# State-space decoder layer: two products of the output projection added before the matmul, and the value tiles of the attention issued at other places

### What does this kernel compute?

```python
h = dA_t * h + dBu_t                         # scan over time, per channel (512) and state (16)
y = jnp.einsum('lbdn,bln->bld', hs, Cp)      # sum over the 16 states
y = y + D_skip * u
y = y * _silu(gate)
return y @ W_out.T
...
x = _layernorm(x + state_space(x))           # x1 in the kernel
...
Q, K, V = query @ W_q.T, keys @ W_k.T, values @ W_v.T    # keys = values = ctx, 1601 rows
m = jnp.max(scores, axis=-1, keepdims=True)
e = jnp.exp(scores - m)
attn = e / (1.0 + jnp.sum(e, axis=-1, keepdims=True))
out = jnp.einsum('bhqk,bhkd->bhqd', attn, V)
```

### Which lines change?

VectorE adds the first halves (blocks 0 and 1) of the products of the last two states, 14 and 15, in place (`last_two`, one operation of 128x512), so that TensorE sends this pair of blocks through W_out once where it sent one for each state: for the states 14 and 15 there are 24 matmul entries where there were 32. Two value tiles (`V_SEAM`) are issued in the projection, ahead of the blocks that wait for that sum. Three tiles stand behind the projection as before, one behind the transposes as before, one new one behind the query matmuls, and the remaining six between the first maxima. ScalarE copies tiles 0 to 2 out ahead of the square root of the norm instead of behind it, and tiles 3 and 4 behind it.

```diff
--- before.py
+++ after.py
@@ -1067,7 +1067,7 @@
 
         names = ("own_delta", "own_du", "mult_done", "summed", "group_out", "h0_in", "h0_done",
                  "step_done", "start_set", "dbu_done", "scan_done", "hc_done", "y_done", "sum_zero", "place_loaded",
-                 "y_gated", "c_rows", "c_step", "c_gated", "prod_done", "proj_done", "x1T_in", "x1T_done", "q_in", "q_raw", "q_step",
+                 "y_gated", "c_rows", "c_step", "c_gated", "prod_done", "sum_done", "proj_done", "x1T_in", "x1T_done", "q_in", "q_raw", "q_step",
                  "first_in", "first_act", "first_dve", "v1_set", "mask_loaded", "v_loaded", "v_in", "v_out", "neg_loaded",
                  "a_done", "a_max", "m_step", "b_done", "p_done",
                  "pv_done", "x_out", "sums_in", "den_inv", "on_done", "o_done", "bias_step", "row_set", "x2_done", "x2T_in",
@@ -1108,7 +1108,7 @@
         X_LAST = 9
 
         LATE_Q = [1] + list(range(PER_G, U, PER_G))
-        V_GAP = (3, 4, 4)
+        V_SEAM, V_GAP = 2, (5, 6, 7)
         LATE_AFTER = {0: [13]}
 
         def pairs_of(q):
@@ -1331,13 +1331,15 @@
                 act.activation(rt[:, 0:1], keep["ident"][:, 0:1], ACT.Sqrt)
 
                 act.wait_ge(s["row_set"], 1)
+                for t in range(V_SEAM + 1):
+                    value_out(t)
                 norm.scalar(act, eps)
-                value_out(0)
-                value_out(1)
-                value_out(2)
+                for t in range(V_SEAM + 1, V_GAP[0]):
+                    value_out(t)
                 act.wait_ge(s["x1T_in"], 1)
                 act.copy(x1T[:, 0, :], t_ps[0][:, 0:CH]).then_inc(s["x1T_done"], 1)
-                value_out(3)
+                for t in range(V_GAP[0], V_GAP[1]):
+                    value_out(t)
                 for e in range(HP):
                     act.wait_ge(s["first_in"], e + 1)
                     act.mul(Qg[0][0:MAX0, e, :], first_ps[e][0:MAX0, 0:CH], float(HD) ** -0.5).then_inc(
@@ -1348,7 +1350,7 @@
                 for m in range(DK):
                     act.wait_ge(s["q_in"], m + 1)
                     act.mul(qraw[:, m, :], t_ps[m][:, 0:CH], float(HD) ** -0.5).then_inc(s["q_raw"], 1)
-                for t in range(4, KT):
+                for t in range(V_GAP[1], KT):
                     value_out(t)
 
                 for u in range(U):
@@ -1741,11 +1743,22 @@
                 states_of(len(GROUPS) - 1)
                 for k in range(1, DB):
                     out_part(y, k)
-                for i, n in enumerate(LAST):
-                    for k in range(DB):
-                        pe.wait_ge(s["prod_done"], 2 * i + k // 2 + 1)
-                        out_part(hC if i == 0 else h[:, n % HB, :, 1:], k, stop=(n == NS - 1 and k == DB - 1))
-                for t in range(V_GAP[0]):
+                one, two = (h[:, n % HB, :, 1:] for n in LAST[1:])
+                for k in range(DB):
+                    pe.wait_ge(s["prod_done"], k // 2 + 1)
+                    out_part(hC, k)
+                pe.wait_ge(s["prod_done"], 4)
+                for k in range(DB // 2, DB):
+                    out_part(one, k)
+                for t in range(V_SEAM):
+                    value_tile(t)
+                pe.wait_ge(s["sum_done"], 1)
+                for k in range(DB // 2):
+                    out_part(two, k)
+                pe.wait_ge(s["prod_done"], 6)
+                for k in range(DB // 2, DB):
+                    out_part(two, k, stop=(k == DB - 1))
+                for t in range(V_SEAM, V_GAP[0]):
                     value_tile(t)
                 pe.wait_ge(keep["x1_done"], LT)
                 for k in range(DK):
@@ -1816,6 +1829,13 @@
                         dve.wait_ge(s["y_done"], LAST[0] + 1)
                     out = hC[:, ds] if i == 0 else h[:, n % HB, ds, 1:]
                     dve.tensor_tensor(out, h[:, n % HB, ds, 1:], Cg[i][:, ds], ALU.mult).then_inc(s["prod_done"], 1)
+
+                def last_two():
+
+                    ds = slice(0, DB // 2)
+                    one, two = (h[:, n % HB, ds, 1:] for n in LAST[1:])
+                    dve.wait_ge(s["prod_done"], 5)
+                    dve.tensor_tensor(two, two, one, ALU.add).then_inc(s["sum_done"], 1)
 
                 def maximum(k, u, a):
 
@@ -1884,6 +1904,8 @@
                     for k in range(2):
                         own_scan(LAST[i], k)
                         gated(i, k)
+                        if (i, k) == (2, 0):
+                            last_two()
 
                 norm.vector(dve, lambda t: y_ps[t][:, 0:D], lambda t: x1[:, t, :], s["proj_done"], keep["x1_done"])
                 dve.wait_ge(s["x1T_in"], 2)
```

### What did one profiled run look like?

How to read it: one execution, slowest core, us unless ns; L and a number is a source line. 1 busy time by engine, 2 the same in 40 slices (tenths; PEclk the granted TensorE clock), 3 DMA queues, 4 the chain that set the end, 5 groups by cost and what they waited for, 6 DMA issues and landing times.

```text
span 435.7 us, 7262 instructions; the slowest of 8 cores (432.4 to 435.7 us)
## 1 busy us (share of the span) xinstructions
PE 395.3 (91%) x2733; PEld 246.2 (57%) x2733; DVE 366.3 (84%) x404; ACT 320.7 (74%) x477; POOL 174.1 (40%) x127
## 2 busy tenths in 40 slices
PE   3999979766699999999999999999999999999994
PEld 2544434524566666666666666658774555555573
DVE  1884999999988899999999999998388988887343
ACT  1558999989996979797979797960435677787443
POOL 0010069586778166666666666690030100000000
PEclk9999989987699999999999999999999999999999
DMA  6576300134070001010102010199428992000000
GB/s 171 141 190 231 90 0 0 61 82 79 6 153 7 2 1 50 2 50 0 50 2 49 2 50 2 68 182 140 75 66 128 137 215 59 2 2 2 0 2 27
DMA packets 23008, 28.03 MB, mean 64 GB/s; under 512 B 7938, under 2 KB 18531, under 8 KB 22564
## 3 DMA queue, kind: packets, MB, share of 16 engines
q1 hardware_dynamic: 21628, 26.57, 27.8%
q0 software_dynamic: 144, 0.82, 1.4%
q10 hardware_dynamic: 1200, 0.14, 0.2%
HBM read 23.41 MB, written 4.12 MB: 63 GB/s over the span
## 4 chain that ended last, share of the span: by engine, by line
PE 49%; DVE 19%; issue 15%; ACT 8%; DMA 4%; POOL 2%; DVEq 0%; SPq 0%; POOLq 0%; ACTq 0%
DVE weighted L1784 8%; PE tiled_ps L1487 8%; PE pv_ps L1628 6%; PE max_ps L1557 5%; PE exp_ps L1592 5%; PE sum_ps L1504 4%; PE in_ps L302 4%; PE out_ps L1525 3%; DVE h L1807 3%; PE v_ps L1538 2%; PE z_ps L346 2%; PE in_ps L312 2%; DMA w_in<-in_WinT 2%; DVE S L771 2%; DMA scratch_kd<-kpart 1%
## 5 line engine op out<-in xcount | busy, mean ns | idle before, releaser
L1784 DVE TENSOR_TENSOR weighted<-tiled_ps,duT 128x1024 f32<-128x1024 f32 x112 | 129.9, 1209 | 7.0 <-PE tiled_ps L1487 6.9
L1487 PEld LDWEIGHTS tiled_ps<-ident,decay 128*128 128x128 f32 x888 | 96.4, 141 | 49.0 <-ACT decay L1314 32.8
L1314 ACT ACTIVATE decay<-S,A 128x896 f32<-128x896 f32 x120 | 114.5, 1037 | 1.9 <-DVE duT L864 1.9
L1487 PE MATMUL tiled_ps<-ident,decay 128*128 128x128 f32 x888 | 110.6, 276 | 2.0 <-DVE duT L864 2.0
L1360 ACT ACTIVATE PT<-exp_ps 128x512 f32<-128x512 f32 (+1 forms) x104 | 56.3, 596 | 24.9 <-PE exp_ps L1592 24.5
L1822 DVE TENSOR_REDUCE half<-max_ps 128x1 f32<-128x802 f32 x64 | 61.3, 988 | 10.4 <-PE max_ps L1557 10.0
L1504 PE MATMUL sum_ps<-weighted,Bm 128*2 128x512 f32 x448 | 58.3, 592 | 4.4 <-DVE weighted L1784 4.4
L1404 POOL TENSOR_TENSOR hC<-h,C_spread 128x512 f32<-128x512 f32 x26 | 30.9, 1189 | 56.2 <-DVE h L1807 56.2
L1807 DVE TENSOR_TENSOR_SCAN h<-dA,dBu 128x514 f32<-128x514 f32 x32 | 44.4, 1389 | 1.0
L1393 POOL TENSOR_TENSOR dBu<-du_own,B_spread 128x1024 f32<-128x1024 f32 x16 | 38.2, 2393 | 1.7 <-DMA B_spread<-scratch_bcd 1.7
L1592 PE MATMUL exp_ps<-Qg,Kg 102*128 102x256 bf16 (+1 forms) x208 | 33.7, 273 | 0.7 <-DVE Qg L1836 0.7
(11 more groups left out here) (207 smaller groups left out, 573.0 us busy)
## 6 DMA issues: line engine op xcount, KB each, us to landing
Kg<-scratch_kd SPq DMA_DIRECT2D x24, 200.1 KB
scratch_kd<-kpart SPq DMA_DIRECT2D x6, 384.0 KB, 5.1
B_spread<-scratch_bcd SPq DMA_DIRECT2D x8, 256.0 KB, 4.0
xT<-in_xT_before SPq DMA_DIRECT2D x4, 451.0 KB, 9.2
C_spread<-scratch_bcd SPq DMA_DIRECT2D x7, 256.0 KB, 3.7
mask_first<-in_mask SPq DMA_DIRECT2D x1, 1601.0 KB, 13.0
ctx<-in_ctxT SPq DMA_DIRECT2D x3, 512.0 KB, 10.9
pos_all<-in_kpos SPq DMA_DIRECT2D x1, 800.5 KB, 8.4
```

Of the source, the lines that this page charges most:

```text
L1314: act.activation(E[:, q % EB, d, :], S[:, d, p * SW:(p + 1) * SW], ACT.Exp, scale=A[:, d, n:n + 1]).then_inc(s["exp_done"], 1)
L1487: mm = pe.transpose(tiled[p % TB][:, j, d * P:(d + 1) * P], E[:, (SPANS * n + b * SPANS // NB) % EB, d, at:at + P], keep["ident"][:])
L1784: dve.tensor_tensor(W[:, p % WB], tiled[p % TB][:], duT[:, 2 * i:2 * i + 2, :], ALU.mult).then_inc(s["mult_done"], 1)
```

### How fast was the old version?

| what | value |
|---|---|
| time, median of 3 runs | 437.71 us (437.62 to 438.16) |
| span of the profiled execution, slowest of 8 cores | 435.7 us (cores from 432.4) |
| busy: TensorE, VectorE, ScalarE, GpSimd | 91%, 84%, 74%, 40% |
| end of the state products' 32 matmul entries (core 0) | 307.06 us |
| first matmul of the first maximum (core 0) | 315.46 us |
| granted TensorE clock in each stretch from 292 to 340 us | 1.00 |

### What was expected?

TensorE was taken to bound the end of the projection, so the norm starts no earlier; 0.4 us lost at the root less 0.3 us won among the maxima gave no measurable change: 437.8 us, range 437.1 to 438.6 us.

### What happened to the run time?

Change in run time: +0.63%.

The changed kernel took 441.36 us in the median (from 440.09) and the kernel before 437.89 us; the ratio is 1.0063, with a 95% interval of 1.0041 to 1.0084. Timed a second time, it came to 1.0037 (1.0020 to 1.0055). The change makes the kernel slower, by some 1.6 to 2.8 us. Executions in which one die took longer at a lower clock are left out of all ratios and means, though not of the two medians.

What follows compares the result with a forecast made beforehand.

Steps and rivals of the forecast that it cites:

- The norm starts no earlier: End of the projection: 8 entries (1.7 us) out, two value tiles (1.7 us) in; VectorE's added 0.69 us fits its slack.
- The square root 0.4 us later: Gap of the norm: ScalarE copies the third tile first, moving the root from 307.84 to 308.25 us, first maximum 0.4 us later.
- 0.3 us back among the maxima: First maxima: a pair of maximum and tile costs 1.21 us, a maximum alone 0.92 us, so 0.3 us is won.
- The tile behind the query matmuls goes into idle time and is free: Ahead of the first maximum: the tile fits TensorE's 1.05 us of idle time and costs nothing.
- The sum puts the clock at nothing: The sum, 0.4 less 0.3 us, has no term for a lower TensorE clock behind the idle time before the rows of maxima.
- the slower end: Some 2 us idle ahead of the rows of maxima lowers TensorE's clock behind it: about 439.0 us; chance of slower 0.12.

### Why was the prediction wrong?

The forecast was no change (437.8 us, 0.4 us lost and 0.3 us won); the kernel took 441.36 us. Beside the later square root, which was foreseen, two causes make it slower, and both arise between the norm and the first exponentials: a value tile on the path to the first maximum, which costs 0.91 us, and a fall of TensorE's clock behind an idle gap of 2.77 us, which costs 1.3 us on six of eight cores in one profile and 1.0 to 2.6 us on all eight in another. Below, the seam is the stretch from the first matmul of y (the sum of the first states' products) through W_out to the first exponential's matmul, and the attention the one from there to the transposes of x2; the rows of maxima are the four matmuls ahead of the first exponential's.

**The norm starts no earlier: right.** The addition on VectorE takes 8 matmul entries out and the two tiles put 8 in. From the first matmul of y to the end of the projection it took 14.97 us before and 14.98 us after. What the first idea of the change saves, 1.7 us of TensorE, is spent at once on two tiles, which then are missing where they lay in VectorE's shadow.

**The square root 0.4 us later: right.** It moved from 15.75 to 16.14 us behind the first matmul of y, since ScalarE first copies a tile that is only then computed. With the copy behind the root, and the two other causes removed, it was 15.70 us. Of the 0.39 us, 0.06 us came back between the root and the transposes of x1.

**0.3 us back among the maxima: right.** From the first maximum to the rows of maxima it took 11.24 us before and 10.94 us after.

**The tile behind the query matmuls goes into idle time and is free: wrong.** This step read 1.05 us of idle time ahead of the first maximum from core 0 and took it for a property of the kernel. Cores 1 to 7 of the same execution have none; there the maximum follows the last query matmul at once. Core 1, kernel before:

```profile
310.66 1.89 PE L1766 MATMUL x1T_ps<-x1T,out_wq 128*128 128x256 f32 x8
312.39 0.51 PE L1557 MATMUL max_ps<-Kg,Qg 102*128 102x401 bf16 x2
...
313.02 0.42 DVE L1896 TENSOR_TENSOR Qg<-q_first,q_second 16x256 bf16<-16x256 f32 x1 [0.47 <-ACT q_second L1346]
```

The profile gives core 0's wait to VectorE's second operation on Qg. Core 1 shows that the first maximum doesn't need it: there it ends at 313.44 us, 1.05 us behind the start of the maximum. Core 0 waited for something else. The load of the small matrix negI, for which the kernel waits there, on core 0:

```profile
L1250 SPq DMA_DIRECT2D negI<-in_negI x1: 370/370/370, 297.3 to 297.3; - x1
...
DMA to landing us min/median/max: 17.7/17.7/17.7
```

It was issued at 297.3 us and landed 17.7 us later, at 315.0 us; the maximum started at 315.46 us. On cores 1 to 7 it landed between 309.4 and 313.6 us and held up nothing. So on seven cores the tile stands in the path: from the transposes of x1 to the first maximum it took 4.76 us before and 5.67 us with the tile, and with the tile moved behind the eighth maximum 4.81 to 4.85 us on four cores; on the four others the late load had taken its place as the last to end. On core 0 alone the changed kernel's seam is 0.27 us shorter: in that execution its load was in time, and the tile's 0.91 us stood where 1.21 us of waiting had been.

**The sum puts the clock at nothing: wrong.** The prediction named a fall of the clock as the way to lose, at about 1.2 us, but left it out of its sum: it estimated the gap at some 2 us and gave the slower end 12 in 100. The price was near (1.3 us on most cores); that it wouldn't come was the error, and the mean over the eight cores was 1.0 us in one profile and 1.6 us in the other. The gap is 2.77 us: all three tiles that had stood behind the seventh and the eighth maximum are gone, and the chain there is VectorE's (two reductions and five small operations). In the gap's wake the granted clock falls from 1.00 to 0.50. Three observations tie the fall to the gap. With five extra matmuls in it, and nothing else changed, 0.61 us stay idle, all eight cores keep a clock of 1.00, and the attention takes the 92.22 us of the kernel before; the mean span fell by 0.99 us. With the gap put into the kernel before by leaving out three tiles, the clock fell on all eight cores and the kernel became slower, ratio to the kernel before 1.0036 (1.0019 to 1.0053), though it did 2.6 us less of TensorE's work. The rest of the change alone doesn't bring the fall: the kernel with the gap filled holds all of it. The Trainium skill's page "TensorE: Matmul & The Clock Gate", section "What's actually happening", says that half rate is the default state and that activity releases it, with two levels only; on the levels the trace agrees, with 1.00 and 0.50 and shares between them only in stretches that hold both. The same section has the monitor run freely, not started by the kernel. That fits what the profiles show, one instruction stream with six cores losing 1.3 us in one execution and eight losing 1.0 to 2.6 us in another, but no run here shows the monitor itself.

**The sum.** 0.39 less 0.06 plus 0.91 less 0.30 us make the 0.94 us of the seam on seven cores; with core 0, which gained 0.27 us, the mean of the eight is 0.79 us. The clock adds 1.0 us (the mean of six cores at 1.3 and two at none) to 1.6 us (the mean of the second profile): about 1.8 to 2.4 us. The mean span of the eight cores rose by 1.82 us when the changed kernel was timed the second time. The ratios of the slowest core's time, 1.0063 and 1.0037, are 2.8 and 1.6 us. With only the gap filled the mean span was 1.21 us above that of the kernel before in the first round of runs (four executions, ratio 1.0048, 1.0027 to 1.0068) and 0.83 us in the second (eleven executions, ratio 1.0022, 1.0002 to 1.0043). With the tile moved as well it was 0.08 us above (ratio 1.0013, 0.9995 to 1.0030), and with the root put ahead of the copy as well 0.24 us below (ratio 1.0005, 0.9987 to 1.0023). So the mean spans fit the stretches within about 0.4 us. What stays open is why the slowest core's time of the kernel with the gap filled was 2.1 us above in the first round, more than its mean span: the seam and all behind it were the same in both of its profiles. The first matmul of y, ahead of which the change touches nothing, starts up to 4.9 us apart on the cores of one execution, and the slowest core sets the time; that this is the reason is argued, not shown.

### What carries over to other kernels?

Before a piece of work is put into idle time, look for that idle time on every core: here one core of eight had it, and its cause was a load that was late on that core alone. An idle gap of TensorE in another engine's shadow isn't free to widen: the two value tiles that lay there at no cost filled it, and when they and the tile before them went to other places, 0.3 us was won among the maxima and 1.0 us or more lost to the clock on most cores. When filler work is spread over a kernel, look at the gaps that are longest after the move, not only at those on the path before it; that a better spread of the same tiles would beat the kernel before wasn't tried.

### What did the runs show of the hardware?

Behind an idle gap of 2.77 us between stretches in which TensorE was mostly busy the clock fell to half on six, eight and eight of eight cores in three profiles; behind gaps of 0.54 to 0.62 us it stayed at 1.00 on all eight cores of each of five profiles. The price on one core was between nothing and 2.6 us, from the same instructions.

A load of 32 KB, issued behind larger ones, took 11.8 us on one core of the kernel before and 17.7 us on another, and 19.2 us on a core of the kernel with the tile moved. Its landing set the start of the first maximum on one core of the kernel before and on five of the kernel with the tile moved (on one of these by only 0.04 us); the maximum started 0.34 to 0.46 us behind the landing. It held up one core of the changed kernel too, in its second profile. Where the profile showed a releaser for the longest of these waits, 0.93 to 1.21 us, it named VectorE.
